# LayerNorm sums pre-added on VectorE, later hooks and more buffers in a fused attention and FFN block

**Profile.** How to read it: one execution, slowest core, us unless ns; L and a number is a source line. 1 busy time by engine, 2 the same in 40 slices (tenths; PEclk the granted TensorE clock), 3 DMA queues, 4 the chain that set the end, 5 groups by cost and what they waited for, 6 DMA issues and landing times.

```text
span 2994.9 us, 40549 instructions; the slowest of 8 cores (2972.0 to 2994.9 us)
## 1 busy us (share of the span) xinstructions
PE 2905.1 (97%) x13504; PEld 1320.3 (44%) x13504; DVE 1822.1 (61%) x2637; ACT 910.5 (30%) x1220; POOL 254.5 (8%) x480
## 2 busy tenths in 40 slices
PE   8999999999999999999889999999999999999999
PEld 4454444444444444444334444444444444444444
DVE  7465056676777776854544777777645466438336
ACT  3365433112243442233443434423323201210110
POOL 1000000000000000010000000000000000001000
PEclk8999999999999999999999999999999999999999
DMA  9678468776877777876877676686677989868954
GB/s 209 153 151 194 150 150 186 176 164 143 200 155 152 154 155 203 207 136 131 190 176 163 143 153 145 151 206 149 129 158 190 246 188 228 194 141 184 231 111 121
DMA packets 234666, 506.63 MB, mean 169 GB/s; under 512 B 16992, under 2 KB 114400, under 8 KB 230368
## 3 DMA queue, kind: packets, MB, share of 16 engines
q0 software_dynamic: 68544, 241.20, 47.3%
q1 hardware_dynamic: 156704, 210.40, 22.0%
q10 hardware_dynamic: 9216, 52.43, 5.4%
HBM read 616.17 MB, written 122.68 MB: 247 GB/s over the span
## 4 chain that ended last, share of the span: by engine, by line
PE 79%; DVE 8%; DMA 6%; issue 3%; ACT 2%; DVEq 0%; ACTq 0%; SPq 0%
PE ps L1072 63%; PE ps L1003 9%; PE ps L1028 6%; DVE ta L1738 2%; DMA ta<-spill_d 2%; ACT att L1260 1%; DMA spill_d<-stg 1%; DMA res_d<-att 1%; DMA ta<-ctxt_d 1%; ACT sc L1275 1%; DVE att L1671 1%; DVE ta L1711 1%; DMA trig_d<-ta 1%; DVE att L1668 1%; DMA att<-x_fm 0%
## 5 line engine op out<-in xcount | busy, mean ns | idle before, releaser
L1072 PE MATMUL ps<-ta,wr 128*128 128x512 bf16 x10304 | 2241.6, 380 | 34.0 <-DVE ta L1738 9.5
L1072 PEld LDWEIGHTS ps<-ta,wr 128*128 128x128 bf16 x10304 | 1007.0, 98 | 1261.8 <-issue 60.9
L1003 PE MATMUL ps<-wr 128*128 128x512 bf16 x2048 | 454.7, 383 | 32.6 <-DVE ta L1711 29.2
L1003 PEld LDWEIGHTS ps<-wr 128*128 128x128 bf16 x2048 | 200.9, 99 | 282.9 <-issue 52.6
L1343 ACT ACTIVATE stg<-ps,cst 128x512 bf16<-128x512 f32 x168 | 114.1, 687 | 512.7 <-DVE ps L1862 262.1
L895 POOL DMA_DIRECT2D wr<-h_t x256 | 135.4, 530 | 1439.1 <-PE ps L1072 1203.4
L1825 DVE TENSOR_TENSOR sc<-ps,sc 128x512 f32<-128x512 f32 x96 | 66.3, 691 | 256.2 <-PE ps L1072 240.1
L1711 DVE SCALAR_TENSOR_TENSOR ta<-ps,cst,sc 128x512 bf16<-128x512 f32 x128 | 92.3, 748 | 200.0 <-ACT sc L1275 122.9
L1870 DVE TENSOR_TENSOR ps<-ps,sc 128x512 f32<-128x512 f32 x96 | 67.0, 698 | 200.3 <-PE ps L1072 200.2
L1333 ACT ACTIVATE sc<-ps 128x512 f32<-128x512 f32 x96 | 56.7, 591 | 430.0 <-PE ps L1072 430.0
L1028 PE MATMUL ps<-wr 128*128 128x512 bf16 x768 | 166.1, 379 | 0.0
(11 more groups left out here) (151 smaller groups left out, 1737.5 us busy)
## 6 DMA issues: line engine op xcount, KB each, us to landing
wr<-h_t POOLq DMA_DIRECT2D x256, 512.0 KB, 8.1
wr<-w_t POOLq DMA_DIRECT2D x96, 512.0 KB, 8.7
spill_d<-stg SPq DMA_DIRECT2D x68, 512.0 KB, 11.6
wr<-fw_t POOLq DMA_DIRECT2D x64, 512.0 KB, 7.5
ta<-spill_d ACTq DMA_DIRECT2D x32, 896.0 KB, 13.0
ctx_d<-att SPq DMA_DIRECT2D x32, 512.0 KB, 7.9
att<-ctx_d SPq DMA_DIRECT2D x32, 512.0 KB, 7.6
ctxt_d<-att SPq DMA_DIRECT2D x32, 512.0 KB, 6.3
```

Source lines behind the costliest of these rows:

```text
L1003: ins = tensor.matmul(psum[2 * q + which][:, 0:C], ring_w(item, 8 * which + k), xn_mov(s, k, half), start=(k == 0), stop=(k == 7))
L1072: ins = tensor.matmul(psum[bank][:, 0:C], ring_w(item, k), ta(slot, k), start=(start and i == 0), stop=(i == nk - 1), skip_group_check=not ...
```

**Starting point.**

| | before |
|---|---|
| time, median of 3 (us) | 3002.7 |
| time of the profiled execution (us) | 2996.49 |
| span of the profiled core (core 5) (us) | 2994.9 |
| spans of all cores (us) | 2972.0 to 2994.9 |
| TensorE busy (us, share) | 2905.1 (97%) |
| VectorE busy (us, share) | 1822.1 (61%) |
| ScalarE busy (us, share) | 910.5 (30%) |
| TensorE's share of the chain that ended last | 79% |

**Reference program.**

```python
def _layernorm(x, axis=-1, eps=1e-5):
    m = jnp.mean(x, axis=axis, keepdims=True)
    v = jnp.var(x, axis=axis, keepdims=True)
    return (x - m) / jnp.sqrt(v + eps)

xn = _layernorm(x)
# attention part, on xn
magnitude = sigmoid(xn @ W_mag.T + b_mag) * 5.0
phi = random_phases * position * 0.01
mem_r = cumsum(magnitude * xn * cos(phi)); mem_i = cumsum(magnitude * xn * sin(phi))
inv_sqrt = 1.0 / sqrt(cumsum(magnitude) + 1e-08)
phi_q = phi + xn @ W_q.T + b_q
# retrieved_r, retrieved_i: (mem_r, mem_i) * inv_sqrt turned by phi_q
context = concatenate([xn * cos(phi), xn * sin(phi), retrieved_r, retrieved_i])
h = layernorm(context) * ln_g + ln_b
out = gelu(h @ W1.T + b1) @ W2.T + b2
# FFN part, on xn
h = silu(xn @ w1.T * s1) * (xn @ w2.T * s2)
h = gelu(h @ h1.T * h1s)
h = gelu(h @ h2.T * h2s)
return x + xn + out + h @ w3.T * s3
```

**Modification.**

- For chunks 4 to 15 VectorE adds the eight blocks of the cast x and of its squares down to two (new step `pre`), and TensorE sums 2 + 2 blocks against the ones instead of 8 + 8.
- The prefix chain (chunks 4 to 11) takes three hooks a chunk instead of two (`pre`, `lb`, then `lc` with the next `la`) and starts seven hooks earlier. The x of chunks 4 and 5 goes to other memory, so that it can be loaded earlier.
- TensorE carries out the sums one hook later than before in the first `fw` stage and the second (`SUMS`); ScalarE carries out `norm` one hook later, and `mida` and `midb` in the second `fw` (`LATER`).
- The cosine and sine blocks have four buffers instead of two, `norm`'s input three instead of two.
- At a stage boundary of the seven-product stages VectorE does some outputs and weight sums ahead of the long operand sums; the order of a few instructions at the start changes.

```diff
-JOBS[_h[14]] += [("la", 4)]
+JOBS[_h[7]] += [("la", 4)]
 for k in range(4, 12):
-    JOBS[_h[15 + 2 * (k - 4)]] += [("lb", k)]
-    JOBS[_h[16 + 2 * (k - 4)]] += [("lc", k)] + ([("la", k + 1)] if k < 11 else [])
+    JOBS[_h[8 + 3 * (k - 4)]] += [("pre", k)]
+    JOBS[_h[9 + 3 * (k - 4)]] += [("lb", k)]
+    JOBS[_h[10 + 3 * (k - 4)]] += [("lc", k)] + ([("la", k + 1)] if k < 11 else [])
...
-JOBS[_h[0]] += [("la", 12)]
+JOBS[_h[0]] += [("la", 12), ("pre", 12)]
...
-    JOBS[_h[2 + 2 * i]] += [("lc", 12 + i), ("res", 4 + i)] + ([("la", 13 + i)] if i < 3 else [])
+    JOBS[_h[2 + 2 * i]] += [("lc", 12 + i), ("res", 4 + i)] + ([("la", 13 + i), ("pre", 13 + i)] if i < 3 else [])
...
+FW1 = hooks_of(("fw", 1))
+LATER = [[] for _ in range(NH + 2)]
+SUMS = [[] for _ in range(NH + 2)]
+for _i in range(NH):
+    for _step in JOBS[_i]:
+        lag = _step[0] == "norm" or _i in FW1 and _step[0] in ("mida", "midb")
+        LATER[_i + (1 if lag else 0)].append(_step)
+        if _step[0] in ("la", "midc"):
+            SUMS[_i + (2 if _i in FW1 or _i < 32 else 1)].append(_step)
...
     def n_raw(j):
-        return 1024 * (j % 2)
+        return (0, 1024, 7168)[j % 3]
...
     def tr_cs(b, first, n):
-        o = (1 * 16 + 12 + 2 * (b % 2)) * C + first
+        o = ((1 + b % 4 // 2) * 16 + 12 + 2 * (b % 2)) * C + first
...
             m, q = aux(k)
-            for b in range(8):
-                tensor.matmul(psum[m][:, 0:S], ONES, xb_blk(k, b), start=(b == 0), stop=(b == 7))
-            for b in range(8):
-                ins = tensor.matmul(psum[q][:, 0:S], ONES, sq_blk(k, b), start=(b == 0), stop=(b == 7))
+            n = 8 if k < 4 else 2
+            if k >= 4:
+                tensor.wait_ge(v_pre, k - 3)
+            for b in range(n):
+                tensor.matmul(psum[m][:, 0:S], ONES, xb(k, b * S, S), start=(b == 0), stop=(b == n - 1))
+            for b in range(n):
+                ins = tensor.matmul(psum[q][:, 0:S], ONES, sq(k, b * S, S), start=(b == 0), stop=(b == n - 1))
             ins.then_inc(p_ln, 1)
...
-            for step in JOBS[HOOK[s, o, half]]:
+            for step in LATER[HOOK[s, o, half]]:
                 kind, i = step[0], step[1]
                 if kind == "la":
                     cast_x(i)
...
                     scalar.wait_ge(v_trig, i + 1)
-                    if i >= 2:
-                        scalar.wait_ge(st_trig[par], 16 * (i // 2))
+                    if i >= 4:
+                        scalar.wait_ge(st_trig[i % 4], 16)
...
+        def pre(k):
+
+            vector.wait_ge(a_sqx, k + 1)
+            n1 = tick(vector.tensor_tensor(out=xb(k, 0, 1024), in0=xb(k, 0, 1024), in1=xb(k, 1024, 1024), op=ALU.add))
+            n2 = tick(vector.tensor_tensor(out=sq(k, 0, 1024), in0=sq(k, 0, 1024), in1=sq(k, 1024, 1024), op=ALU.add))
+            after(n1)
+            n1 = tick(vector.tensor_tensor(out=xb(k, 0, 512), in0=xb(k, 0, 512), in1=xb(k, 512, 512), op=ALU.add))
+            after(max(n1, n2))
+            vector.tensor_tensor(out=sq(k, 0, 512), in0=sq(k, 0, 512), in1=sq(k, 512, 512), op=ALU.add
+                                 ).then_inc(v_pre, 1)
...
+                if o == 0 and came and came[0] not in T_KIND:
+                    s4(u)
+                    s1_s2(u + 1, 128 * nk)
                 if o == 0 and came:
                     for p in range(1 if EARLY[s] else 0, 2):
                         sum_of(came, "T4", p)
...
                     parts = range(1 if early else 0, 2)
+                    if not rkind:
+                        c21(u)
+                        c12(u)
                     if reload:
                         for p in parts:
                             sum_of(s, "T1", p)
                     if not rkind:
-                        c21(u)
-                        c12(u)
                         pair_sum(s, "T1")
```

More of the change, by code:

```diff
@@ L348, in build_program @@
     ld_c, ld_pos = sem("ld_c"), sem("ld_pos")
-    ld_x, ld_w = sems("ld_x", 4), sems("ld_w", RING)
+    ld_x, ld_w = sems("ld_x", 6), sems("ld_w", RING)
     ld_b = {q: sems("ld_" + q + "_", 2) for q in ("B11", "B12", "B21", "B22")}
     ld_e = {q: sem("ld_e_" + q) for q in ("B11", "B12", "B21", "B22")}
-    ld_r, ld_l, ld_mg, ld_n = sems("ld_r", NRING), sems("ld_l", 2), sems("ld_mg", 2), sems("ld_n", 2)
+    ld_r, ld_l, ld_mg, ld_n = sems("ld_r", NRING), sems("ld_l", 2), sems("ld_mg", 2), sems("ld_n", 3)
     ld_mx, ld_mq, ld_nm = sem("ld_mx"), sem("ld_mq"), sem("ld_nm")
     st_res, st_xn, st_xp, st_ctx, st_mr = sem("st_res"), sem("st_xn"), sem("st_xp"), sem("st_ctx"), sem("st_mr")
-    st_trig, st_g, st_q, st_r = sems("st_trig", 2), sems("st_g", NG), sems("st_q", NQ), sems("st_r", NRING)
+    st_trig, st_g, st_q, st_r = sems("st_trig", 4), sems("st_g", NG), sems("st_q", NQ), sems("st_r", NRING)
     st_tf, st_n = sems("st_tf", 2), sems("st_n", 4)
@@ L369, in build_program @@
     v_tick, v_const, v_cast = sem("v_tick"), sem("v_const"), sem("v_cast")
+    v_pre = sem("v_pre")
     v_var, v_xn, v_res, v_tab, v_trig = sem("v_var"), sem("v_xn"), sem("v_res"), sem("v_tab"), sem("v_trig")
@@ L435, in x_buf @@
     def x_buf(k):
-        return k if k < 4 else k % 2
+        return k if k < 6 else k % 2
     def x_count(k):
@@ L442, in x_ap, with x_flat, xb, sq @@
     def x_ap(k):
+        if k in (4, 5):
+            return ap(TAF, (k * 16 + 8) * 256, [[TAFP, 128], [S, 8], [1, S]])
         return ap(ATT, x_buf(k) * 2048, [[ATTP, 128], [S, 8], [1, S]])
[L445 to L451, removed]
-        if k < 4:
-            return ap(TA, xb_off(k), [[TAP, 128], [1, 2048]])
-        return ATTB[:, 2 * 4096:2 * 4096 + 2048]
-    def sq_all(k):
-        if k < 4:
[L458 to L469, removed]
+    def x_flat(k):
+        if k in (4, 5):
+            return ap(TAF, (k * 16 + 8) * 256, [[TAFP, 128], [1, 2048]])
+        return ap(ATT, x_buf(k) * 2048, [[ATTP, 128], [1, 2048]])
+    def xb(k, first, n):
+        if k < 4:
+            o = (4 * 16 + 8 + 4 * (k % 2)) * C
+        elif k < 6:
+            o = ((k - 4) * 16 + 8) * C
+        else:
+            return ATTB[:, 2 * 4096 + first:2 * 4096 + first + n]
+        return TA[:, o + first:o + first + n]
+    def sq(k, first, n):
+        if k < 4:
+            o = (5 * 16 + 8 + 4 * (k % 2)) * C
+        elif k < 6:
+            o = (0 * 16 + 12 if k == 4 else 2 * 16 + 8) * C
+        else:
+            return ATTB[:, 2 * 5120 + first:2 * 5120 + first + n]
+        return TA[:, o + first:o + first + n]
     def small(which, k):
@@ L512, in n_raw, with n_loads @@
     def n_raw(j):
-        return 1024 * (j % 2)
+        return (0, 1024, 7168)[j % 3]
+    def n_loads(t, j):
+        return 16 * ((6, 5, 5)[j % 3] * t + j // 3 + 1)
     N_R2, N_M = 2048, 2560
@@ L678, in load_raw @@
                            in_=ap(ctx_d, (t * 32 + j) * 128 * TT, [[TT, 128], [16 * 128 * TT, 2], [1, TT]])
-                           ).then_inc(ld_n[j % 2], 16)
+                           ).then_inc(ld_n[j % 3], 16)
         def store_norm(t, j):
@@ L685, in hook @@
         def hook(s, o, half):
+            for t, j in [z[1:] for z in LATER[HOOK[s, o, half]] if z[0] == "norm"]:
+                sync.wait_ge(a_nrm, 16 * t + j + 1)
+                store_norm(t, j)
+                if j + 3 < 16:
+                    load_raw(t, j + 3)
             for step in JOBS[HOOK[s, o, half]]:
@@ L694, in hook @@
                         sync.wait_ge(st_res, 64)
-                        load_x(4)
-                        load_x(5)
+                        load_x(6)
+                        load_x(7)
                     elif i in (4, 5):
@@ L704, in hook @@
                         sync.wait_ge(st_xp, 16 * 8)
-                        sync.wait_ge(st_trig[0], 64)
-                        sync.wait_ge(st_trig[1], 64)
+                        for par in range(4):
+                            sync.wait_ge(st_trig[par], 32)
                         load_lite(0)
@@ L712, in hook @@
                         sync.dma_start(out=xn_dram(xp_d, (i - 4) // 4, i % 4), in_=xn_out(i)).then_inc(st_xp, 16)
-                        load_x(i + 2)
+                        if i >= 6:
+                            load_x(i + 2)
                     else:
@@ L719, in hook @@
                                    in_=tr_cs(i, 0, 2 * C)
-                                   ).then_inc(st_trig[i % 2], 16)
+                                   ).then_inc(st_trig[i % 4], 16)
                 elif kind == "lite" and step[2] == 1:
@@ L756, in hook @@
                         load_raw(t, 1)
[L757 to L762, removed]
+                        load_raw(t, 2)
                 elif kind == "carry":
@@ L848, in fw @@
             if s[1] == 0:
+                sync.wait_ge(p_ln, 4)
+                load_x(4)
+                load_x(5)
                 sync.wait_ge(v_xn, 4)
@@ L966, in hook @@
         def hook(s, o, half):
[L967 to L973, removed]
+            for step in SUMS[HOOK[s, o, half]]:
```

(48 more changed lines are left out.)

**Outcome.** Faster: a run takes 1.4% less time than it did.

The ratio of the changed kernel's time to the kernel before is 0.986, with a 95% interval of 0.9832 to 0.9889: 1.4% faster, 42 us of about 3000 (33 to 50 us by the interval). The median after is 2959.64 us.

A forecast was written before the change was run, and what follows sets the result against it. The prediction took TensorE, busy 97% of the span, as the bound: gains of 18.6 + 10 + 18 + 7 + 5 = 58.6 us less 6 us of new waits leave about 52 us, so 2950 us, range 2932 to 2974.

The forecast's parts named there:

- 6 us of new waits: `h1` and first gated stage: VectorE waiting for ScalarE's squares and x loads, and fuller hooks, take off 6 us.
- the later hooks: Gated-product waits in `norm` hooks and waits ahead of sums (line 962): one hook later removes 18 us and 7 us.
- 22 + 8.5 us of waits: TensorE's waits for the gated product (22 us, 18 counted as gain) and at line 962 (8.5 us, 7 counted).
- The step that failed: First gated stage: four buffers remove 10 us; hooks with `lb` and `trig` come close to TensorE's 7.07 us.
- the four trigonometric buffers: Trigonometric blocks: four buffers remove TensorE's 7.04 us wait behind ScalarE's store stall and 2.9 us of clock dip, 10 us.
- the ones matmuls: Chunks 4 to 15: 48 of 192 matmuls are left, freeing 18.6 us of TensorE's 24.8 us.
- The 2.9 us that the prediction added for the clock: Behind the 7.04 us wait: 44 matmuls took 12.57 us at granted clock 0.90, costing another 2.9 us.
- New waits in `h1`: `h1`: VectorE waits in its hook for ScalarE's squares and through them for x loads, part of 6 us.
- The stage boundaries: Lines 1738 and 1806: the new order touches part of 18.1 us of waits and gains 5 us.
- The rival: All 12 chunks: in-order x waits hold VectorE some 4 us beyond slack, taking back about 50 us, ending at 3000 us.

**Why the prediction came out as it did.**

The time, 2959.64 us, lies in the range of 2932 to 2974 us around a forecast of 2950, the direction is right, and within 2% had the largest chance; the sum behind it is not right. It had 58.6 us of gains less 6 us of new waits, about 52 us, and 42 us were measured. Its largest errors ran against each other.

**What made the kernel faster: the later hooks.** This is the main cause of the measured 1.4%. With ScalarE's `norm`, `mida` and `midb` and TensorE's sums of the second gated stage put back into their old hooks, the changed kernel's ratio to before went from 0.986 to 0.9974: 34 us of the 42 were gone. With these later hooks and the third input buffer alone put into the kernel before, it was 36 us faster (ratio 0.9881). The prediction had the mechanism. Each engine works through its hook in order; ScalarE waited for VectorE's multiplications of the same hook ahead of its next Silu, so VectorE's gated product and then TensorE stood still, 2.3 and 0.5 us in turn. One hook later the product is ready. But the prediction counted only 18 + 7 = 25 us for this. The second gated stage fell from 259.3 to 226.6 us, 32.7 us. Almost all of the 22 + 8.5 us of waits vanished, 3.5 us being left, so the discounts were too large by 2 us. The rest is a term that the sum did not have: with the waits in place the matmuls of the stage ran below full clock on some cores and not on others, the code being the same. Before the change five cores had a granted clock of 0.99 in that stretch and three of 0.95 to 0.96; after it all have 0.99 or 1.00. On the profiled cores TensorE's busy time in the stage fell by 3.6 us with the change.

**The step that failed: the first gated stage.** The prediction took 10 us for the four trigonometric buffers and two thirds of 18.6 us for the ones matmuls of chunks 4 to 11, and set against them a share of 6 us of new waits, which it placed first of all in `h1`. That term was far too small. The stretch up to the first projection matmul, which should have fallen by over 15 us, went from 272.3 to 271.4 us: on the profiled core TensorE waited 14.75 us in that stage, where it had been 7.3 us, and two groups of 16 matmuls behind the waits took 4.92 and 6.25 us instead of 3.61. The buffers alone, in the kernel before, did what was forecast: the wait for them was gone and the stretch took 265.8 us. (The 2.9 us that the prediction added for the clock come from durations and stand; the granted clock over those 12.57 us was 0.76, not 0.90.)

By the traces it was the prefix chain, begun seven hooks earlier and stretched to three hooks a chunk, that took the rest back, in two ways. Its casts and squares (3.8 us) now share hooks with the trigonometric blocks (1.9 us behind a wait of up to 5.4 us for VectorE), and so do the table loads of the chunks' rstd (2 x 1.28 us); all of it stands ahead of the next Silus: waits of 1.3 to 4.0 us, and 16 matmuls that took 6.25 us instead of 3.61. And SyncE issued the first trigonometric store at 103.7 us instead of 91.0 us. It works in order, that store stands behind the four residual stores and the wait for them, and the last of these was not issued until 85.0 us, where it had been 72.3 us; one took 16.7 us to issue, where the longest had been 3.9 us. TensorE stood 6.16 us behind that even with four buffers, and 13.17 us with two. Why the residual stores took longer to issue is open. The two loads of x that now come ahead of them may be the cause, but the kernel before with the later hooks alone, which has no such loads, also spent 11.4 us on one of these stores. With the trigonometric stores issued ahead of that wait the stretch took 268.1 us, so the late stores are about 3 us of it, and the overlapping hooks the larger part; that split is read from the traces, and no run moved the chain alone.

**The ones matmuls: right mechanism, too large a price.** The forecast of 18.6 us took busy time per matmul, 0.129 us. But the busy time of a short group counts the end of its last matmul, which overlaps the next group. The timeline has 16 of them from 152.53 to 154.27 us before, 1.74 us a chunk, and four from 202.43 to 202.86 us after, 0.43 us; that is 15.7 us for 12 chunks:

```profile
152.53 1.04 PE L949 MATMUL ps<-att,cst 128*128 128x256 bf16 x8
153.40 1.04 PE L951 MATMUL ps<-att,cst 128*128 128x256 bf16 x8
154.27 13.98 PE L1003 MATMUL ps<-wr 128*128 128x512 bf16 x64
...
202.43 0.38 PE L974 MATMUL ps<-att,cst 128*128 128x256 bf16 x2
202.64 0.38 PE L976 MATMUL ps<-att,cst 128*128 128x256 bf16 x2
202.86 20.88 PE L1024 MATMUL ps<-wr 128*128 128x512 bf16 x96
```

The Trainium skill, "TensorE: Matmul & The Clock Gate" (section "Wait — 56ns, not 53.3ns?"), has N / 2.4 GHz and about 2.5 ns from start to start, by which 109 ns is an estimate for 256 columns; the trace agrees, with 1.74 / 16 = 109 ns. Taken out alone, the adds cost 13 us by the ratios and 11.4 us by the mean span, so VectorE's work gives back some 2 to 4 us, of which 3.9 us can be seen as TensorE's waits for the last add: 1.7 us in the first stage and 2.2 us in `h1`.

**New waits in `h1`: right, and small.** TensorE waited once for the adds there, 2.2 us. The stages from `h1` to `w3` took 3.1 us less, where four chunks at 1.31 us are 5.2 us.

**The stage boundaries: 5 us expected, nothing found that is clear of the spread.** On the profiled cores the waits for the weight sums fell from 8.6 to 5.1 us and those for the operand sums from 9.5 to 8.8 us, 4.2 us in all. But the waits for two of VectorE's adds on the seven-product blocks rose from 15.4 to 19.1 us. In the mean of the eight cores the first two kinds fell by 3.5 us (15.3 to 11.8) and the adds' rose by 3.5 us (14.4 to 17.9), so the gain went from one wait to another. Why is not shown. The part of the kernel after the second projections went from 1395.8 to 1394.9 us, which is within its spread.

**The rival**, that waits for x hold VectorE by 4 us in every chunk and take about 50 us back, did not come: in the first stage TensorE's timeline has no wait after that of the eighth trigonometric block, while the sums of chunks 6 to 11 go on.

**What to carry to other kernels.**

When side work is threaded through a main loop on in-order engines, put the two ends of a handover between engines in different slots: here that, with one more input buffer, was worth 36 us of 3000, with no instruction saved. Before moving such a chain, write down for each slot what every engine then does in it and waits for, the issuing engine of the DMAs too; here the saving of 15.7 us of matmuls met a new schedule whose waits came to 14.75 us in the first 160 us, where there had been 7.3 us. Price short matmuls by start to start from a timeline, not by busy time.

**What the runs showed of the hardware that was not expected.**

A stall can cost more than its idle time. After 4.00 us of idle time at 150 us into the changed kernel, 16 matmuls ran at a granted clock of 0.56 and took 2.6 us longer than at full clock. Here is the view of that stretch and its neighbours (window: length, TensorE busy, its weight loads, VectorE, ScalarE, GpSimd, granted clock, DMA share, GB/s):

```profile
95.95:154.02 58.07, 44.59 (x200) 19.34 (x201) 37.22 (x61) 32.46 (x43) 3.17 (x6) 0.96 0.72 155
154.02:160.11 6.09, 6.09 (x16) 2.17 (x17) 2.93 (x6) 0.69 (x1) 0.00 (x0) 0.56 0.06 19
160.11:273.60 113.49, 113.29 (x538) 52.38 (x536) 76.48 (x114) 59.41 (x66) 8.46 (x16) 1.00 0.75 144
```

Not every stall does so: after 1.27 and 1.62 us idle the next matmuls ran at full rate (16 in 3.61, 32 in 7.07 us), and after 3.11 us 16 took 5.08 us. Nor does the length of the wait alone decide: with the trigonometric stores issued earlier, at the same place of the program, 16 matmuls took 3.61 us behind a wait of 2.26 us on one core and 5.29 us behind one of 2.27 us on another.
